# First attention layer of an eight-core transformer kernel: the causal mask as an identity product in PSUM, row maxima by pairs of heads, and a new order of work

## Chip, cores and metric

One Trainium2 chip, all 8 cores, one launch. Each core works on 2 of 16 sequences and exchanges nothing with the others. The metric is the device time of the slowest core in microseconds (us); lower is better. The engines are named as the profile names them: PE (TensorE), with its weight loads as PEld, DVE (VectorE), ACT (ScalarE), POOL (GpSimd) and SP (the queue that issues DMAs).

## What is computed

Each sequence has 256 tokens of width 128 and goes through six stages, each with a layernorm ahead of it and a residual behind it: ffn0, attn0, ffn0, ffn1, attn1, ffn1. The two ffn layers are dense sums over 8 experts with top-2 weights. The change is in attn0:

```python
scores = einsum('bhqd,bhkd->bhqk', qs, ks_full) * sem_scale \
       + einsum('bhqd,bhkd->bhqk', qg, kg_full) * geo_scale      # 16 heads, 1 null key + 256 keys
mask   = concatenate([ones((t, 1)), tril(ones((t, t)))], axis=1)  # the null key is always seen
scores = where(mask, scores, NEG)
out    = einsum('bhqk,bhkd->bhqd', softmax(scores), v_full)       # then out @ wo
```

In both kernels the null key is worked out on DVE and POOL, apart from the 256 other keys.

## The kernel before

**Two streams and an order written out.** Each core holds its two sequences as stream 0 and stream 1. For each engine a generator per stream yields after every step, and the string `TURNS[engine]` says by its digits whose step comes next: 0 and 1 are the streams, 2 and 3 are preparations that belong to no stream (on ACT 2 casts the weights of ffn0 and 3 those of ffn1; on POOL 2 is the low part of ffn1's weights). An engine runs its instructions strictly in this order, so that a step that waits holds up every step behind it. A planner wrote the strings.

**An ffn layer (`ffn_pe`, `ffn_act`, `ffn_dve`, `ffn_pool`)** has 8 or 16 steps j. `up(j)` is six products on PE, DVE scales by the expert weight (L391 or L396), ACT takes the square of the relu (L345, and L350 once more in full precision), POOL or DVE subtracts to get a low part (L368, L406), and `down(j)` is six products (L261, L262, L267). Matmul operands are split into a high and a low part of type fp32r. ffn1's raw weights come in eight pieces; ACT casts each (L1025) and POOL subtracts its low part in two halves (L1032, L1034), in turns between other steps.

**The front of attn0**, per stream: layernorm (DVE L146 to L157, PE L178, ACT copy L185), projection (PE L541), copy (ACT L634), rotary (POOL L728, DVE L796 and L799), casts of queries and keys into staging tiles (ACT L644 to L649), low parts (L510), 16 transposes on PE (L552), one copy of the queries (ACT L653) and four of the keys, one for each place of a head in its set (ACT L660). The first head's scores need the first of these four, the second the second, all others all four.

**First pass over the 16 heads.** PE writes the scores of one head into one of the stream's four PSUM banks (L561: 128 queries by 128 keys; L562: the other 128 queries by 256 keys). DVE reads them with a fused add and row maximum against an SBUF tile `mask` (L769, two instructions a head, each with a read of the accumulator behind it) and releases the bank after every head. After each half of the heads, `place_maxima` on DVE (L783, L785, L787) writes the negative maxima as two more columns of the query staging tile, PE transposes it again (L571) and ACT copies it (L664): from there on the product itself subtracts the row maximum.

**Second pass.** PE writes transposed scores (L588, L589) into a bank given by `BANK`; ACT takes the exponential of 384 columns (L683). POOL's `keep(pair)` zeroes what is above the diagonal in the two diagonal blocks with two selects (L703), and `values(j)` on PE (L534, four heads) waits for two such pairs. POOL's product of the null key (L747) runs after the sixth pair. Bank 0 of the second pass (head 14) also waits for ACT's copy of the first half of the sums (L619). Then come PE L600, DVE L849 to L855, PE L605, ACT L692, PE L610 and DVE L860, which adds to the stream's rows x.

**Order around the change.** On PE stream 0's layernorm transposes of attn0 stand ahead of stream 1's `up(3)` of ffn0, its projection behind `up(3)`, and its 16 transposes behind stream 1's whole ffn0. On ACT stream 0's copy L185 stands behind stream 1's first ffn0 step and its copies L634 behind the sixth; five of the eight casts of ffn1's weights stand ahead of stream 1's last ffn0 step, three behind it.

Of the kernel before, what the change touches and what calls it, by code (L numbers as in the profile page):

```python
# [21 lines left out]
P = 128  # L22
D = 128
T = 256
# [17 lines left out]

NULLS_AFTER = 5
# [37 lines left out]
class Link:  # L81
# [5 lines left out]
    def __call__(self, instruction):  # L87
# [8 lines left out]
        "004003333333333033333010120023000210001000201001111111111011010101100001010010100000000001011111111111111111"  # L96
        "100000010011100000001001000100101110011101101101001001101000101010000110110101001011000101101111100111000101"
        "000111000100100000010110111010100110111001111101101011110100101100001001101001001010001010110101001111011111"
        "111011111"),
    "scalar": (  # L100
        "002222020222000010010000030000331013110111111111011311001300000133111111110000000000000000000100111111101111"
        "111011110110010000100100000000011011101110111110011001100010000100010000010100100110100100111100111101011001"
        "110111001111111110111011000000000000000000000001101111111111111011111011101010000100000100010000011000011011"
        "000111011101111101111111111111"),
    "gpsimd": (
        "001000221110000022122122111120000000220022211110111110100011120001000020010110000100111111111111000001101110"
        "0010000010010111111111"),
    "tensor": (
        "000000000000120001000000000000001010000101111110101111111111111111111111100100010000001000101000110001010101"
        "001000101001000111110000111001111011011111101101110110100101000000110000000000000001000101000111111101011110"  # L110
        "111111010111100010011011000010010000001001000001000000100100110001011100110000110001100110001101111101101111"
        "110111111011101111110100100011111111000011000001000100110101010101010000010111110010010011101110111111101101"
        "110101010010010000100010000000010000100000010010010010101000111000111100110110100101111111110110011101111111"
# [370 lines left out]

def bank_read(s, h):

    return (s.for_pool, 1 + routed(h)) if h in ROUTED else (s.s2_biased, h + 1 - routed(h))


def biased_ready(s, h):  # L490

    return (s.from_pool, PAIRS + routed(h)) if h in ROUTED else (s.s2_biased, h + 1 - routed(h))
# [741 lines left out]
```

## Time and profile before

| | us |
|---|---|
| median of 3 runs | 302.72 (302.17 to 304.5) |
| the profiled execution | 302.99 |
| its span on the slowest core (core 7) | 301.3 |
| spans of the eight cores | 295.8 to 301.3 |

The profile is one execution, on its slowest core; times count from the span's start. Busy time of an engine is the time in which at least one of its instructions runs. PEclk is the granted clock of TensorE as a share of 2.4 GHz: 1.00 is 2.4 GHz, 0.50 is 1.2 GHz. Matmuls overlap in the pipeline, so that the step from one start to the next says more than a duration.

### The profile page before, as it was taken

The numbers are of one execution on the slowest core, as the hardware profiler recorded it, in microseconds if no ns is written. First come the engines' busy times: TensorE is split into PE (matmuls) and PEld (weight loads), VectorE is DVE, ScalarE is ACT, GpSimd is POOL, SyncE is SP. The second block draws the span as 40 slices with busy tenths as digits, with TensorE's granted clock in tenths as the row PEclk, the third lists the DMA queues.
The fourth block names the chain that finished last, engine by engine and source line by source line (L and its number), as shares of the span: only waits on it lengthen the run. The fifth ranks groups of instructions, "written<-read, shape, count | busy, mean of one in ns | idle before, by whom it ended". The sixth has DMA issues, their size and how long they took to land.

```text
span 301.3 us, 5928 instructions; the slowest of 8 cores (295.8 to 301.3 us)
## 1 busy us (share of the span) xinstructions
PE 258.9 (86%) x1992; PEld 231.8 (77%) x1992; DVE 223.1 (74%) x776; ACT 207.3 (69%) x401; POOL 146.3 (49%) x186
## 2 busy tenths in 40 slices
PE   2399897669978789899999999978978499999995
PEld 1289686458866479789999989847856379989995
DVE  2799976478854676788799677975887748988563
ACT  2579889947657467588678669529666857678562
POOL 1024279950599233045767577340433506528752
PEclk9999998575799977999999999975599979999999
DMA  6999930000000000000499990000000000000001
GB/s 62 336 258 236 286 54 0 1 1 2 0 3 0 2 0 1 2 0 1 71 131 132 129 102 2 0 0 1 2 0 3 1 2 0 1 2 1 2 0 38
DMA packets 15711, 14.07 MB, mean 47 GB/s; under 512 B 1520, under 2 KB 13632, under 8 KB 15680
## 3 DMA queue, kind: packets, MB, share of 16 engines
q1 hardware_dynamic: 15680, 13.68, 24.8%
q8 instruction: 16, 0.26, 0.4%
q14 instruction: 15, 0.12, 0.2%
HBM read 12.37 MB, written 1.31 MB: 45 GB/s over the span
## 4 chain that ended last, share of the span: by engine, by line
PE 57%; DVE 18%; ACT 9%; POOL 8%; issue 6%; DMA 1%; DVEq 0%; POOLq 0%; ACTq 0%
PE s_banks L237 6%; PE s_banks L267 6%; PE s_banks L239 5%; PE s_banks L238 5%; PE s_banks L262 5%; PE s_banks L261 5%; PE s_banks L534 3%; PE s_banks L588 3%; PE s_banks L562 3%; ACT s_kT L660 3%; PE s_banks L247 2%; PE s_banks L541 2%; PE s_banks L561 2%; DVE s_scaled L391 2%; PE s_banks L552 2%
## 5 line engine op out<-in xcount | busy, mean ns | idle before, releaser
L368 POOL TENSOR_TENSOR s_h_lo<-s_h,s_h_hi 128x512 fp32r<-128x512 f32 x56 | 75.9, 1365 | 76.6 <-ACT s_h L350 72.5
L345 ACT ACTIVATE s_h_hi<-s_scaled 128x512 fp32r<-128x512 f32 x96 | 59.4, 630 | 15.7 <-DVE s_scaled L396 9.4
L396 DVE SCALAR_TENSOR_TENSOR s_scaled<-s_banks,b,s_wb 128x256 f32<-128x256 f32 x128 | 54.2, 475 | 16.7 <-PE s_banks L239 13.2
L237 PE MATMUL s_banks<-s_x_hi,ffn_up_hi 128*128 128x256 f32 x192 | 58.4, 304 | 4.7 <-DVE ffn_up_lo L1034 4.1
L238 PE MATMUL s_banks<-s_x_lo,ffn_up_hi 128*128 128x256 f32 x192 | 55.7, 290 | 0.0
L239 PE MATMUL s_banks<-s_x_hi,ffn_up_lo 128*128 128x256 f32 x192 | 55.6, 290 | 0.0
L261 PE MATMUL s_banks<-s_h_hi,ffn_down_hi 128*128 128x256 f32 x192 | 50.6, 286 | 0.2 <-ACT s_h_hi L345 0.2
L262 PE MATMUL s_banks<-s_h_hi,ffn_down_lo 128*128 128x256 f32 x192 | 49.9, 282 | 0.0
L350 ACT ACTIVATE s_h<-s_scaled 128x512 f32<-128x512 f32 x76 | 47.0, 620 | 0.0
L237 PEld LDWEIGHTS s_banks<-s_x_hi,ffn_up_hi 128*128 128x128 f32 x192 | 38.1, 199 | 7.1 <-issue 4.4
L267 PE MATMUL s_banks<-s_h_lo,ffn_down_hi 128*128 128x256 f32 x192 | 38.8, 286 | 0.9 <-DVE s_h_lo L406 0.9
L238 PEld LDWEIGHTS s_banks<-s_x_lo,ffn_up_hi 128*128 128x128 f32 x192 | 38.3, 200 | 0.1
L239 PEld LDWEIGHTS s_banks<-s_x_hi,ffn_up_lo 128*128 128x128 f32 x192 | 38.2, 199 | 0.0
L261 PEld LDWEIGHTS s_banks<-s_h_hi,ffn_down_hi 128*128 128x128 f32 x192 | 36.4, 190 | 0.4 <-ACT s_h_hi L345 0.4
L262 PEld LDWEIGHTS s_banks<-s_h_hi,ffn_down_lo 128*128 128x128 f32 x192 | 36.5, 190 | 0.0
L267 PEld LDWEIGHTS s_banks<-s_h_lo,ffn_down_hi 128*128 128x128 f32 x192 | 29.4, 190 | 1.4 <-DVE s_h_lo L406 1.4
L588 PE MATMUL s_banks<-s_q2T,s_kT 128*128 128x256 f32 x64 | 22.1, 382 | 5.4 <-ACT s_oT L619 3.9
L561 PE MATMUL s_banks<-s_kT,s_qT 128*128 128x128 f32 x64 | 21.9, 342 | 5.4 <-ACT s_kT L660 2.8
L391 DVE SCALAR_TENSOR_TENSOR s_scaled<-s_banks,s_wb 128x512 f32<-128x512 f32 x32 | 21.2, 681 | 5.1 <-PE s_banks L239 3.9
L562 PE MATMUL s_banks<-s_kT,s_qT 128*128 128x256 f32 x64 | 24.6, 416 | 0.0
L769 DVE CUSTOM_DVE_ANT_0 s_junk<-s_banks,mask 128x128 bf16<-128x128 f32 x64 | 19.0, 353 | 7.0 <-PE s_banks L562 7.0
L316 ACT COPY s_wb<-s_banks 128x512 f32<-128x512 f32 x32 | 18.7, 583 | 6.6 <-PE s_banks L247 6.5
(159 smaller groups left out, 543.8 us busy)
## 6 DMA issues: line engine op xcount, KB each, us to landing
ffn_up_raw<-in_up SPq DMA_DIRECT2D x4, 512.0 KB, 12.6
ffn_down_raw<-in_down SPq DMA_DIRECT2D x4, 512.0 KB, 13.3
table_k<-curves_dram SPq DMA_DIRECT2D x16, 128.0 KB, 7.5
table_q<-curves_dram SPq DMA_DIRECT2D x16, 128.0 KB, 9.9
ffn_up_raw<-in_up SPq DMA_DIRECT2D x4, 256.0 KB, 8.2
ffn_down_raw<-in_down SPq DMA_DIRECT2D x4, 256.0 KB, 8.2
curves_dram<-s_curves SPq DMA_DIRECT2D x4, 256.0 KB, 14.1
wqkv<-in_wqkv SPq DMA_DIRECT2D x2, 192.0 KB, 4.0
```

Source lines behind the costliest of these rows:

```text
L237: mm(u, f.up_hi[:, k, :], m.x_hi[:, :], start=True, stop=False)
L238: mm(u, f.up_hi[:, k, :], m.x_lo[:, :], start=False, stop=False)
L239: last = mm(u, f.up_lo[:, k, :], m.x_hi[:, :], start=False, stop=True)
L261: mm(y, f.down_hi[:, k, :], h, start=k == 0, stop=False)
L262: mm(y, f.down_lo[:, k, :], h, start=False, stop=False)
L267: q = mm(y, f.down_hi[:, k, :], h, start=False, stop=last and i == 1 and f.b2 is None)
L345: nc.scalar.activation(m.h_hi[:, j % NH, :], m.scaled[:, j % NS, :], rounded).then_inc(s.hi_full, 1)
L350: nc.scalar.activation(m.h[:, j % NH, :], m.scaled[:, j % NS, :], rounded).then_inc(s.h_full, 1)
L368: nc.gpsimd.tensor_tensor(m.h_lo[:, j % NH, :], m.h[:, j % NH, :], m.h_hi[:, j % NH, :].bitcast(fp32), ALU.subtract).then_inc(s.lo_pool, 1)
L396: i = v.scalar_tensor_tensor(out=m.scaled[:, j % NS, k * T:(k + 1) * T], in0=s.ps[:, j % NU, k * T:(k + 1) * T], scalar=f.b1[:, 2 * j + k: ...
L562: mm(o[:, P:HC], q[:, P:T], w.kT[:, h, 0:T], start=True, stop=True).then_inc(s.s1_full, 1)
L588: mm(o[:, 0:T], w.kT[:, h, 0:P], q[:, 0:T], start=True, stop=True)
```

## The change

Only attn0 (`f.null`) is touched, and the four strings. A tile `masks` of type fp32r holds the two triangular blocks (0 and -1e30), for queries by keys and for keys by queries; it is copied from the DMA's tile once, on DVE. In each pass PE first writes, for every head, the product of the identity and that block into both diagonal blocks of the bank (256 columns, `start=True`), and the two score products add to it. DVE takes plain row maxima of two heads by one instruction for the first query tile and one for the second, and releases banks by pairs. POOL's selects are gone; `values` waits for the exponentials themselves, and DVE waits for POOL's null product before it uses it.

```diff
+    def mask_scores(bank, which):
+        masked = s.ps[:, bank, :].rearrange("p (a c) -> p a c", c=T)[:, :, 0:P]
+        mm(masked, g.ident_r[:, :], f.masks[:, which, :].unsqueeze(1).broadcast_to([P, 2, P]), start=True, stop=False, ...)
...
     def values(j):
-        if f.null:
-            pe.wait_ge(s.from_pool, 2 * (j + 1))
-        else:
-            pe.wait_ge(s.p_raw, H * b + HPS * (j + 1))
+        pe.wait_ge(s.p_raw, H * b + HPS * (j + 1))
...
         if h >= 4:
-            pe.wait_ge(s.s1_read, H * b + h - 4 + 1)
+            pe.wait_ge(s.s1_read, reads_before(f) + s1_reads(f, h - 4))
+        if f.null:
+            mask_scores(h % 4, 0)
         q, o = w.qT[:, h // HPS, :], s.ps[:, h % 4, :]
-        mm(o[:, 0:P], q[:, 0:P], w.kT[:, h, 0:P], start=True, stop=True)
-        mm(o[:, P:HC], q[:, P:T], w.kT[:, h, 0:T], start=True, stop=True).then_inc(s.s1_full, 1)
+        mm(o[:, 0:P], q[:, 0:P], w.kT[:, h, 0:P], start=not f.null, stop=True, ...)
+        mm(o[:, P:HC], q[:, P:T], w.kT[:, h, 0:T], start=not f.null, stop=True, ...).then_inc(s.s1_full, 1)
...
+        if f.null:
+            mask_scores(BANK[h], 1)
         q, o = w.q2T[:, h // HPS, :], s.ps[:, BANK[h], :]
...
-    def keep(pair):
-        pool.wait_ge(s.p_raw, 2 * pair + 2)
-        for at in (0, T):
-            d = w.probs[:, pair % NPR, :, at:at + P]
-            i = v.affine_select(out=d, in_=d, pattern=[[0, 2], [1, P]], compare_op=ALU.is_ge, fill=0.0, base=0, channel_multiplier=-1)
-        i.then_inc(s.from_pool, 1)
...
+    def pair_maxima(pair):
+        dve.wait_ge(s.s1_full, 2 * pair + 2)
+        banks, here = slice(2 * pair % 4, 2 * pair % 4 + 2), slice(2 * pair, 2 * pair + 2)
+        for t, (lo, hi) in enumerate(((0, P), (P, HC))):
+            i = v.tensor_reduce(w.top[:, t, here], s.ps[:, banks, lo:hi], AX.X, ALU.max)
+        i.then_inc(s.s1_read, 1)
...
+                v.tensor_copy(masks[:, :, :], mask[:, :, :])
```

Read against the generators, the new strings move these steps:

- PE: stream 1's ffn0 begins earlier among stream 0's. Stream 0's layernorm transposes of attn0 now stand behind stream 1's `down(4)`, its projection behind `down(5)`. Stream 1's layernorm transposes and projection stand ahead of stream 0's 16 transposes, stream 1's 16 transposes behind stream 0's sixth head of the first pass. From stream 0's second pass on, heads and `values` of the two streams alternate much as before.
- ACT: stream 0's copy L185 and its copies L634 stand behind stream 1's last ffn0 step; all eight casts of ffn1's weights stand ahead of stream 1's sixth step; stream 1's copies L185 and L634 stand ahead of stream 0's query copy.
- POOL: eight of the sixteen halves of ffn1's low parts stand among ffn0's steps (before: two); none stands between the two streams' second passes.
- DVE: stream 1's gate and first steps of ffn0 come earlier; the maxima of a pair are one step.
- SP: the order of the DMAs is the same; the mask is one tile of the same size.

## Rows read from the trace of the kernel before

**Rows 1.** The page: span, busy time by engine, the chain by engine.
```profile
span 301.3 us, 5928 instructions; the slowest of 8 cores (295.8 to 301.3 us)
...
PE 258.9 (86%) x1992; PEld 231.8 (77%) x1992; DVE 223.1 (74%) x776; ACT 207.3 (69%) x401; POOL 146.3 (49%) x186
...
PE 57%; DVE 18%; ACT 9%; POOL 8%; issue 6%; DMA 1%; DVEq 0%; POOLq 0%; ACTq 0%
```
**Rows 2.** Windows: stretch, length, busy PE, PEld, DVE, ACT, POOL; PEclk, DMA.
```profile
14.00:48.60 34.60, 31.60 (x219) 28.21 (x218) 30.56 (x82) 30.15 (x56) 15.61 (x19) 1.00 0.74 191
54.40:74.30 19.90, 15.92 (x71) 13.13 (x71) 13.18 (x80) 13.62 (x19) 10.15 (x14) 0.59 0.00 1
65.00:78.20 13.20, 12.18 (x62) 11.66 (x63) 10.82 (x69) 8.75 (x14) 2.99 (x6) 0.50 0.01 2
74.30:88.90 14.60, 12.93 (x130) 10.92 (x129) 11.26 (x68) 8.92 (x21) 10.30 (x20) 0.86 0.01 2
88.90:102.20 13.30, 11.66 (x125) 8.82 (x123) 6.49 (x21) 9.00 (x24) 10.41 (x22) 1.00 0.01 1
```
**Rows 3.** Timeline, ACT, end of stream 1's ffn0 (start, length, line).
```profile
44.56 1.03 ACT L634 ACTIVATE s_qkv<-s_banks,s_rstd 128x384 f32<-128x384 f32 x2
...
46.53 1.04 ACT L1025 CAST ffn_up_hi<-ffn_up_raw 128x1024 fp32r<-128x1024 f32 x1
...
48.00 0.62 ACT L350 ACTIVATE s_h<-s_scaled 128x512 f32<-128x512 f32 x1
```
**Rows 4.** Timeline, ACT: stream 1's own front of attn0, its first and last copy.
```profile
57.22 0.39 ACT L185 COPY s_xT<-s_banks 128x256 f32<-128x256 f32 x1
...
67.95 4.13 ACT L660 ACTIVATE s_kT<-s_banks,first 128x1024 fp32r<-128x1024 f32 x4
```
**Rows 5.** Timeline, PE: stream 0's first head of the first and of the second pass.
```profile
54.38 0.48 PE L561 MATMUL s_banks<-s_kT,s_qT 128*128 128x128 f32 x1 [1.20 <-ACT s_kT L660]
...
74.26 0.54 PE L588 MATMUL s_banks<-s_q2T,s_kT 128*128 128x256 f32 x1
```
**Rows 6.** Windows, L769 alone, stream 0's first pass: DVE busy.
```profile
54.40:74.30 19.90, 10.35 (x69) 0.59 0.00 1
```
**Rows 7.** Lines by form: POOL's selects, two DVE operations by size (count, busy, mean ns).
```profile
L703 POOL TENSOR_SCALAR_AFFINE_SELECT s_probs<-s_probs 128x256 f32<-128x256 f32 x32 | 12.5, 418 | 13.8 <-ACT s_probs L683 13.7
...
L806 DVE TENSOR_REDUCE s_null_s<-s_null_qk 128x32 f32<-128x256 f32 x2 | 0.8, 408 | 0.0
...
L391 DVE SCALAR_TENSOR_TENSOR s_scaled<-s_banks,s_wb 128x512 f32<-128x512 f32 x32 | 21.2, 681 | 5.1 <-PE s_banks L239 3.9
```
**Rows 8.** Timeline, PE: starts of neighbouring products of 256 columns, and a weight load.
```profile
34.31 0.19 PEld L238 LDWEIGHTS s_banks<-s_x_lo,ffn_up_hi 128*128 128x128 f32 x1
...
46.37 0.28 PE L261 MATMUL s_banks<-s_h_hi,ffn_down_hi 128*128 128x256 f32 x1
46.49 0.28 PE L262 MATMUL s_banks<-s_h_hi,ffn_down_lo 128*128 128x256 f32 x1
...
108.36 0.41 PE L238 MATMUL s_banks<-s_x_lo,ffn_up_hi 128*128 128x256 f32 x1
108.57 0.41 PE L239 MATMUL s_banks<-s_x_hi,ffn_up_lo 128*128 128x256 f32 x1
```
**Rows 9.** Timeline, PE: starts of neighbouring heads, first and second pass.
```profile
70.72 0.31 PE L561 MATMUL s_banks<-s_kT,s_qT 128*128 128x128 f32 x1
71.14 0.31 PE L561 MATMUL s_banks<-s_kT,s_qT 128*128 128x128 f32 x1
...
88.93 0.35 PE L588 MATMUL s_banks<-s_q2T,s_kT 128*128 128x256 f32 x1
89.18 0.33 PE L588 MATMUL s_banks<-s_q2T,s_kT 128*128 128x256 f32 x1
```
**Rows 10.** Timeline, PE: the last `values` of each stream and what they waited for.
```profile
87.77 0.86 PE L534 MATMUL s_banks<-s_probs,s_v 128*32 128x256 f32 x16 [1.30 <-POOL s_probs L703]
101.37 0.86 PE L534 MATMUL s_banks<-s_probs,s_v 128*32 128x256 f32 x16 [0.20 <-POOL s_probs L703]
```

More of the change, by code:

```diff
@@ L41 @@
 PAIRS = H // 2
-NULLS_AFTER = 5
 VALUES_LAG = 4
@@ L482, in routed, with s1_reads, reads_before @@
     return sum(x <= h for x in ROUTED)
+def s1_reads(f, h):
+    return h // 2 + 1 if f.null else h + 1
+def reads_before(f):
+    return 0 if f.null else PAIRS
 def bank_read(s, h):
@@ L535, in values @@
         i.then_inc(s.pv_done, 1)
+    def mask_scores(bank, which):
+        masked = s.ps[:, bank, :].rearrange("p (a c) -> p a c", c=T)[:, :, 0:P]
+        mm(masked, g.ident_r[:, :], f.masks[:, which, :].unsqueeze(1).broadcast_to([P, 2, P]), start=True, stop=False, skip_group_check=True)
     yield from norm_pe(nc, pe, s, g, n)
@@ L566, in attn_pe @@
         pe.wait_ge(s.slots_ready, 2 * b + half + 1)
-        pe.wait_ge(s.s1_read, H * b + H - 3 + half)
+        pe.wait_ge(s.s1_read, reads_before(f) + s1_reads(f, H - 4 + half))
         for jj in range(2):
@@ L739, in attn_pool @@
     if f.null:
-        for pair in range(PAIRS):
-            yield
-            keep(pair)
-            if pair == NULLS_AFTER:
-                yield
-                pool.wait_ge(s.for_pool, 1)
-                v.tensor_tensor(w.nulls[:, :, :, :],
-                                f.v_null[:, :].rearrange("p (h d) -> p h d", d=HD).unsqueeze(1).broadcast_to([P, ST, H, HD]),
-                                w.null_p[:, :].rearrange("p (t h) -> p t h", h=H).unsqueeze(3).broadcast_to([P, ST, H, HD]),
-                                ALU.mult)
+        yield
+        pool.wait_ge(s.for_pool, 1)
+        v.tensor_tensor(w.nulls[:, :, :, :],
+                        f.v_null[:, :].rearrange("p (h d) -> p h d", d=HD).unsqueeze(1).broadcast_to([P, ST, H, HD]),
+                        w.null_p[:, :].rearrange("p (t h) -> p t h", h=H).unsqueeze(3).broadcast_to([P, ST, H, HD]),
+                        ALU.mult).then_inc(s.from_pool, 1)
     else:
@@ L819, in attn_dve @@
     for h in range(H):
-        yield
-        if h == 0:
-            if not f.null:
+        if f.null:
+            if h % 2 == 0:
+                yield
+                pair_maxima(h // 2)
+        else:
+            yield
+            if h == 0:
                 dve.wait_ge(g.load_tables, 16 * 4 * P // COPIES)
-        maxima(h)
+            maxima(h)
         if h % HALF_HEADS == HALF_HEADS - 1:
```

50 lines of the change are left out of this document (27 added, 23 removed).

## The prediction

> **What bounds the kernel now.** I read the page first: PE is busy for 86% of the span and carries 57% of the chain that ended last, DVE 18%, ACT 9%, POOL 8% [rows 1]. That is an average over stages, so the windows come next. In the end of the first ffn layer, 14.0 to 48.6, DVE is busy for 30.6 and ACT for 30.2 of 34.6 us: both are near their limit, POOL with 15.6 is not [rows 2]. In attn0 no engine is full, but PE's clock is: 0.59 while stream 0 makes its first pass (54.4 to 74.3), 0.50 from 65.0 to 78.2 although PE is busy for 12.2 of 13.2 us there, 0.86 in stream 0's second pass and 1.00 in stream 1's [rows 2]. So part of the stage is PE at half speed, part is dependence between engines. The timeline then shows three places. While stream 1 ends ffn0, ACT already works for stream 0's attention (44.56) [rows 3], so stream 0's first head starts at 54.38, and its second pass at 74.26 [rows 5]. Stream 1's second pass starts at 88.93 [rows 9]; its last `values` ends at 101.37 + 0.86 = 102.2 [rows 10]. POOL's selects stand right ahead of both last `values`: PE waited 1.30 us and 0.20 us for them [rows 10].
>
> **The change, priced by stage.** I sum against the profiled execution, 302.99 us (span 301.3); the median of three runs lies 0.27 lower, and that is taken off at the end.
>
> *Mask products.* 2 passes x 16 heads x 2 streams = 64 products of 256 columns more on PE. The trace has the same shape and type: starts of neighbours lie 0.12 us apart at 2.4 GHz and 0.21 us at 1.2 GHz [rows 8]. The sum on PE is 7.7 to 13.4 us. What of it lies on the path is settled stage by stage below.
> The step of 0.12 us holds a weight load, for each of these products has its own: the load at 34.31 takes 0.19 us and is not added to the step [rows 8]. The Trainium skill (TensorE: Matmul & The Clock Gate, The mechanism) says that a weight load overlaps a running product only when it goes to other rows of the array, which would make the identity's load an extra; the rows speak against that. A rival below takes it up.
>
> *Row maxima.* L769 cost DVE 10.35 us for 69 instructions; four make a head, so 0.60 us a head, 1.20 a pair [rows 6]. The new pair is one reduction to 256 and one to 512 inputs. Nearest rows: a reduction over 256 inputs 0.41 us, a pass over 512 out of PSUM 0.68 [rows 7]. Together 1.09 with nothing overlapped; L769's instructions overlap by about a sixth, which gives 0.91. I take 0.95: 0.25 a pair, 4 us on DVE over 16 pairs, with 1.8 to 4.6 as bounds.
> The Trainium skill (VectorE: DVE Perf Modes, Rules for kernel authors) calls `tensor_reduce` the slowest operation of VectorE and advises against it on a hot path; here the row of the reduction (0.41 us) is no dearer than an ordinary pass. By a price at the upper end the gain is 1.8 us of DVE time, and the total hardly moves.
> Banks come free by pairs now: PE's even heads wait up to half a pair (0.5 us) longer, but four banks hold two pairs, so PE fills one while DVE reads the other. I count nothing; where DVE sets the pace, that is already in its sum.
>
> *Selects.* 32 of 0.418 us leave POOL [rows 7]. POOL is not full, so only latency counts: two selects, 0.84 us, between the last exponentials and the last `values` of each stream. The new wait of DVE on POOL's null product costs nothing: that product takes one step and now stands many heads ahead. The mask's copy on DVE is one instruction of a few tenths while DVE is near full; it goes into the uncertainty.
>
> *Order, ffn0 to the first head.* This is the term that speaks against the change. Before, stream 0's layernorm copy, projection copies, rotary and casts lay under stream 1's ffn0, and its transposes were ready when that ended. The new ACT order puts the layernorm copy behind stream 1's last activation. When is that? Before, it ends at 48.0 + 0.62 = 48.6 [rows 3]. Ahead of it three more casts of ffn1 now run (3 x 1.04 = 3.1), while stream 0's copies (0.39 + 1.03) have left: +1.7 [rows 3, 4]. Against it, ACT was idle for 34.6 - 30.15 = 4.45 us in that stretch [rows 2], which the closer interleaving of the two streams can fill. So 45.9 to 50.3; I take 48.6. From that copy on, stream 1's own front shows the way: copy at 57.22, first key copy at 67.95, a quarter of 4.13 for each of the four [rows 4]: 10.7 + 1.0 = 11.8 us. So stream 0's first head at 48.6 + 11.8 = 60.4 in place of 54.38 (57.7 to 62.1), and all keys ready at 63.5. DMAs keep their order, SP's queue is not touched; POOL's eight early halves of low parts delay its `h_lo` steps in ffn0, where POOL had slack.
>
> *First pass of stream 0.* Before, 54.38 to 74.26 [rows 5]. By DVE: of 13.18 us in the stretch 2.8 are not maxima [rows 2, 6]; with 8 pairs x 0.95 = 7.6 that is 10.4 us behind 63.5 and one head (0.4): 74.3, no change. By PE: 20 heads (14 of stream 0, 6 of stream 1) stand there. At 2.4 GHz a head takes 0.25 + 0.12 = 0.37, 7.4 in all, so DVE sets the pace. At 1.2 GHz a head takes 0.42 + 0.21 = 0.63 [rows 8, 9], 12.6 in all, and with 24 transposes of half that width (0.105 each, 2.5) 15.1: 78.6, or +4.3. The clock stood at 0.50 here before while PE was 92% busy [rows 2], so I take the middle: +2.2.
>
> *Second pass of stream 0 with the rest of stream 1's first.* Before, 74.26 to 88.93 = 14.7 us [rows 5, 9]. After, PE at full clock: 26 heads x 0.37 = 9.6, four `values` x 0.86 = 3.4 [rows 10], transposes 0.5: 13.5. The wait of 1.30 us is gone and PE is the bound: -1.2. At the clock of before (0.86) it is 15.7, +1.0. I take -0.8, since the clock rose by itself in this stage before.
>
> *Second pass of stream 1.* Before, 88.93 to 102.2 = 13.3 us. The last two selects go (-0.84); 16 mask products come (+1.9), and PE was idle for 13.3 - 11.66 = 1.6 us here [rows 2]. Between -0.84 and +1.06; I take 0.
>
> *Behind it* the order is nearly that of before, and a shift is carried through: 0, give or take 1. **Sum:** 2.2 - 0.8 + 0 = +1.4 us, 304.4 in the profile's terms, 304.1 for the median.
>
> **Rivals.** *Half clock sets the pace (slower, 309.1).* From 63.5 on PE with masks needs 0.63 us a head at 1.2 GHz against DVE's 0.48. If the clock stays down until the second pass, the first pass costs +4.3, the next stage +1.0 and the last +1.06: +6.4. For it: 13 us at 0.50 with a busy PE in this very place. Against it: more products without a pause, and the exposed front leaves fewer breaks behind 63.5. It decides when the clock rises later than about 74.
> *DVE sets the pace and ACT fills its gaps (faster, 299.0).* If the closer streams win 1.7 us more of ACT's idle time, the front moves by -1.7, the first pass follows DVE at no loss, and the other two give -1.2 and -0.84: -3.7. For it: ACT and DVE are both near full in ffn0 and have 4 us to win each. Against it: stream 0's front has no cover any more.
> *The identity's load is not hidden (slower).* Then each mask product costs another weight load; at the 0.12 step of a product 64 x 0.12 = 7.7 us, perhaps two thirds on the path, 309. The rows of ffn products speak against it.
> That the change does not do what it says is hard to see: the selects and L769 on the mask must be gone from the profile.
>
> **How the numbers follow.** About 1% (3 us) is what a measurement of this kernel can tell from no change, so 299.7 to 305.7 is the same. The forecast, within these, has 0.42; its own range is 300.7 (all terms at their lower ends with the front as taken: 0 - 1.2 - 0.84) to 305.7. Faster has 0.24 (299.0 and below). Slower has 0.34: half clock 0.29, bare load 0.05. The range 299.0 to 309.0 takes in both cases and leaves out about 0.2: a front at its lower bound of 57.7 together with all gains, and half clock in later stages.
>
> **What would show it.** Right: stream 0's first head near 60 and its second pass near 76; mask products 0.12 or 0.21 us apart from their neighbours; no wait of L534 on POOL; pairs near 0.95 us; stream 1's last `values` ending near 103.6. Wrong: a first head before 57; PEclk at 1.00 from about 65 on (the faster case) or at 0.50 beyond 78 (the slower one); a shift that arises behind attn0.

## The result and the profile after

310.3 us (median of 4 runs, 310.03 to 311.2) against 302.93 us for the kernel before in the same session: ratio 1.0242, 95% interval [1.0195, 1.0289]. The change is slower; whether by more than 2% the interval leaves open. The time lies 1.3 us above the predicted range. Medians here and below are over all executions of a kernel, while the ratios and their intervals leave out the few in which some cores ran longer at a lower granted clock, so that differences between kernels are better taken from the ratios. The profiled execution took 311.2 us, with a span of 309.4 us on core 3.

The page of the kernel after (span, busy time by engine, chain by engine), against [rows 1]:

```profile
span 309.4 us, 5930 instructions; the slowest of 8 cores (306.1 to 309.4 us)
...
PE 266.9 (86%) x2056; PEld 240.5 (78%) x2056; DVE 222.3 (72%) x681; ACT 206.6 (67%) x401; POOL 133.9 (43%) x154
...
PE 59%; DVE 19%; ACT 13%; issue 5%; POOL 1%; DMA 1%; DVEq 0%; SPq 0%; ACTq 0%; POOLq 0%
```

PE has its 64 mask products, DVE 95 instructions less, POOL 32 less; ACT has as much to do as before, but 13% of the chain in place of 9%. Windows of the kernel after, columns as in [rows 2]: ffn0 to ACT's last activation, stream 0's first pass, its second pass, stream 1's second pass.

```profile
14.00:55.80 41.80, 34.62 (x201) 31.42 (x202) 36.46 (x81) 32.24 (x58) 21.44 (x18) 0.92 0.60 155
69.00:85.40 16.40, 13.79 (x91) 12.50 (x92) 11.85 (x29) 10.06 (x14) 7.17 (x7) 0.79 0.00 1
85.40:99.40 14.00, 13.84 (x151) 11.86 (x151) 7.65 (x21) 8.76 (x21) 0.63 (x1) 1.00 0.01 2
99.40:112.40 13.00, 12.60 (x140) 10.60 (x139) 6.20 (x24) 9.22 (x25) 1.57 (x3) 1.00 0.00 1
```

The three attention stages are shorter than before (16.4, 14.0 and 13.0 us for 19.9, 14.6 and 13.3 [rows 2]). All of the loss is there when the first of them begins: ffn0 lasts 7.2 us longer, and ACT idles for 41.8 - 32.2 = 9.6 us in it (before: 4.45). The timeline of ACT names the largest of its stops (in brackets the idle time before an instruction, and its releaser), then what answers to [rows 3, 4]: last activation, stream 0's layernorm copy, its first key copy.

```profile
26.49 1.04 ACT L1039 CAST ffn_down_hi<-ffn_down_raw 128x1024 fp32r<-128x1024 f32 x1
32.33 0.37 ACT L330 CAST s_wT<-s_banks 80x256 fp32r<-80x256 f32 x1 [4.80 <-PE s_banks L283]
...
55.13 0.63 ACT L347 ACTIVATE s_h<-s_scaled 128x512 f32<-128x512 f32 x1
55.92 0.37 ACT L182 COPY s_xT<-s_banks 128x256 f32<-128x256 f32 x1 [0.16 <-PE s_banks L175]
...
67.78 1.12 ACT L673 ACTIVATE s_kT<-s_banks,first 128x1024 fp32r<-128x1024 f32 x1
```

ACT's last activation ends at 55.76 (before: 48.6). PE, first head, then a mask product (L544) and its neighbour at half and at full clock, the first head of stream 0's second pass, and the last `values`, against [rows 5, 8, 10]:

```profile
68.95 0.39 PE L544 MATMUL s_banks<-masks,ident_r 128*128 128x256 f32 x1 [1.43 <-ACT s_kT L673]
...
72.78 0.41 PE L544 MATMUL s_banks<-masks,ident_r 128*128 128x256 f32 x1
72.99 0.31 PE L572 MATMUL s_banks<-s_kT,s_qT 128*128 128x128 f32 x1
...
79.80 0.28 PE L544 MATMUL s_banks<-masks,ident_r 128*128 128x256 f32 x1
79.92 0.22 PE L572 MATMUL s_banks<-s_kT,s_qT 128*128 128x128 f32 x1
...
85.41 0.28 PE L601 MATMUL s_banks<-s_q2T,s_kT 128*128 128x256 f32 x1
...
110.73 1.54 PE L538 MATMUL s_banks<-s_probs,s_v 128*32 128x256 f32 x32
```

The first head comes at 68.95 in place of 54.38, 14.6 us later; the last `values` ends at 112.3 in place of 102.2. `values` no longer waits for POOL. The 4.80 us of ACT lead to DVE: in these rows stream 1's gate chain on DVE, then what POOL does beside it.

```profile
26.73 1.38 DVE L440 TENSOR_TENSOR s_ahead<-s_ahead,first 128x128 f32<-128x128 f32 x1
28.14 0.42 DVE L441 TENSOR_REDUCE s_rank<-s_ahead 128x16 f32<-128x256 f32 x1
28.59 0.69 DVE L442 SCALAR_TENSOR_TENSOR s_w<-s_rank,s_glog 128x16 f32<-128x16 f32 x1
29.32 1.22 DVE L450 CAST s_wparts<-s_w 128x80 fp32r<-128x80 f32 x1
30.57 1.23 DVE L451 TENSOR_TENSOR s_wparts<-s_w,s_wparts 128x80 fp32r<-128x80 f32 x1
```
```profile
26.67 1.29 POOL L365 TENSOR_TENSOR s_h_lo<-s_h,s_h_hi 128x512 fp32r<-128x512 f32 x1 [4.66 <-ACT s_h L347]
27.92 1.33 POOL L1046 TENSOR_TENSOR ffn_up_lo<-ffn_up_raw,ffn_up_hi 128x512 fp32r<-128x512 f32 x1
29.21 1.27 POOL L1048 TENSOR_TENSOR ffn_up_lo<-ffn_up_raw,ffn_up_hi 128x512 fp32r<-128x512 f32 x1
30.44 1.26 POOL L1046 TENSOR_TENSOR ffn_down_lo<-ffn_down_raw,ffn_down_hi 128x512 fp32r<-128x512 f32 x1
```

Each DVE step ends about when one of POOL's does (28.11 and 27.96, 29.28 and 29.25, 30.54 and 30.48, 31.80 and 31.70). In the kernel before the same steps stood alone and took about a fifth (there they are L443, L453 and L454):

```profile
29.70 0.28 DVE L443 TENSOR_TENSOR s_ahead<-s_ahead,first 128x128 f32<-128x128 f32 x1
...
30.68 0.20 DVE L453 CAST s_wparts<-s_w 128x80 fp32r<-128x80 f32 x1
30.91 0.24 DVE L454 TENSOR_TENSOR s_wparts<-s_w,s_wparts 128x80 fp32r<-128x80 f32 x1
```

The whole gate chain (from L429 to the end of L451) takes 2.8 us in the kernel before and 6.4 to 7.4 us on seven cores of the change. The eighth, core 7, shows the opposite. There ACT's first cast waits 3.27 us for its weights (ACT, then DVE, then POOL):

```profile
25.66 1.05 ACT L1039 CAST ffn_up_hi<-ffn_up_raw 128x1024 fp32r<-128x1024 f32 x1 [3.27 <-DMA ffn_up_raw<-in_up]
```
```profile
26.26 0.20 DVE L450 CAST s_wparts<-s_w 128x80 fp32r<-128x80 f32 x1
26.50 0.24 DVE L451 TENSOR_TENSOR s_wparts<-s_w,s_wparts 128x80 fp32r<-128x80 f32 x1
```
```profile
29.06 1.27 POOL L1046 TENSOR_TENSOR ffn_up_lo<-ffn_up_raw,ffn_up_hi 128x512 fp32r<-128x512 f32 x1
```

POOL's next steps need what ACT makes behind that cast, and so its halves begin after the gate chain, which takes 2.8 us. Core 7 starts the addition that ends stream 1's ffn0 at 56.9, the others at 58.9 to 60.7, and its span is the shortest of the eight (306.1 us).

### The profile page after: what moved, and what is told of

Read it like the earlier page. It is cut to its first block, busy times and chain, and to the rows that moved or that the text cites. A ratio compares the mean times of both kernels' runs of the same rounds, so it can differ in the third digit from the quotient of the medians.

```text
span 309.4 us, 5930 instructions; the slowest of 8 cores (306.1 to 309.4 us)
## 1 busy us (share of the span) xinstructions
PE 266.9 (86%) x2056; PEld 240.5 (78%) x2056; DVE 222.3 (72%) x681; ACT 206.6 (67%) x401; POOL 133.9 (43%) x154
## 4 chain that ended last, share of the span: by engine, by line
PE 59%; DVE 19%; ACT 13%; issue 5%; POOL 1%; DMA 1%; DVEq 0%; SPq 0%; ACTq 0%; POOLq 0%
PE s_banks L234 6%; PE s_banks L236 6%; PE s_banks L235 6%; PE s_banks L258 5%; PE s_banks L264 5%; PE s_banks L259 5%; PE s_banks L538 4%; ACT s_kT L673 4%; DVE s_scaled L388 3%; PE s_banks L544 3%; PE s_banks L601 3%; PE s_banks L573 2%; PE s_banks L550 2%; PE s_banks L244 2%; PE s_banks L175 2%
## 5 line engine op out<-in xcount | busy, mean ns | idle before, releaser
L365 POOL TENSOR_TENSOR s_h_lo<-s_h,s_h_hi 128x512 fp32r<-128x512 f32 x56 | 74.9, 1345 | 78.9 <-ACT s_h L347 74.1
L393 DVE SCALAR_TENSOR_TENSOR s_scaled<-s_banks,b,s_wb 128x256 f32<-128x256 f32 x128 | 54.9, 478 | 15.5 <-PE s_banks L236 13.2
L235 PE MATMUL s_banks<-s_x_lo,ffn_up_hi 128*128 128x256 f32 x192 | 56.9, 297 | 0.0
L236 PE MATMUL s_banks<-s_x_hi,ffn_up_lo 128*128 128x256 f32 x192 | 56.8, 296 | 0.0
L234 PEld LDWEIGHTS s_banks<-s_x_hi,ffn_up_hi 128*128 128x128 f32 x192 | 39.5, 206 | 8.1 <-issue 4.5
L235 PEld LDWEIGHTS s_banks<-s_x_lo,ffn_up_hi 128*128 128x128 f32 x192 | 39.6, 206 | 0.0
L236 PEld LDWEIGHTS s_banks<-s_x_hi,ffn_up_lo 128*128 128x128 f32 x192 | 39.5, 206 | 0.0
L388 DVE SCALAR_TENSOR_TENSOR s_scaled<-s_banks,s_wb 128x512 f32<-128x512 f32 x32 | 21.4, 682 | 8.2 <-PE s_banks L236 5.6
L544 PE MATMUL s_banks<-masks,ident_r 128*128 128x256 f32 x64 | 22.0, 344 | 3.6 <-ACT s_kT L673 3.1
L573 PE MATMUL s_banks<-s_kT,s_qT 128*128 128x256 f32 x64 | 22.9, 371 | 0.0
L601 PE MATMUL s_banks<-s_q2T,s_kT 128*128 128x256 f32 x64 | 20.9, 343 | 1.9 <-ACT s_oT L632 1.3
L778 DVE TENSOR_REDUCE s_top<-s_banks 128x2 f32<-128x256 f32 (+1 forms) x32 | 16.0, 550 | 8.2 <-PE s_banks L573 8.0
```

What stands on the lines that cost most here:

```text
L234: mm(u, f.up_hi[:, k, :], m.x_hi[:, :], start=True, stop=False)
L235: mm(u, f.up_hi[:, k, :], m.x_lo[:, :], start=False, stop=False)
L236: last = mm(u, f.up_lo[:, k, :], m.x_hi[:, :], start=False, stop=True)
L365: nc.gpsimd.tensor_tensor(m.h_lo[:, j % NH, :], m.h[:, j % NH, :], m.h_hi[:, j % NH, :].bitcast(fp32), ALU.subtract).then_inc(s.lo_pool, 1)
L388: i = v.scalar_tensor_tensor(out=m.scaled[:, j % NS, :].rearrange("p (k t) -> p k t", t=T), in0=s.ps[:, j % NU, :].rearrange("p (k t) -> p ...
L393: i = v.scalar_tensor_tensor(out=m.scaled[:, j % NS, k * T:(k + 1) * T], in0=s.ps[:, j % NU, k * T:(k + 1) * T], scalar=f.b1[:, 2 * j + k: ...
```

## Experiments

Three theories at first. 1: POOL's early halves stop DVE in ffn0. 2: the order itself costs, as stream 0's front loses its cover. 3: the mask products on PE cost. A fourth (an early cast on ACT waits for its weights, and this costs time) came from the fifth run; the expectation of e10 calls it theory 3 too. Strings are shown by their first line. "Old" and "new" order are those of the kernels before and after. The times (median us of the slowest core, ratio to the kernel before on the same chip), with four points of each profiled execution read from the timelines of all eight cores (median of the eight starts): DVE's addition that ends stream 1's ffn0, PE's first head (its first score product) of each of stream 0's passes, DVE's addition that ends stream 1's attn0.

| kernel | us | ratio, 95% interval | ffn0 | first head | second pass | attn0 |
|---|---|---|---|---|---|---|
| before | 302.93 | 1 | 51.7 | 54.4 | 74.3 | 108.5 |
| after | 310.3 | 1.0242 [1.0195, 1.0289] | 59.1 | 68.7 | 85.4 | 118.3 |
| e1 late halves | 310.54 | 1.0265 [1.0224, 1.0305] | 55.3 | 64.3 | 84.7 | 117.6 |
| e2 old order | 301.62 | 0.9961 [0.9942, 0.9981] | 52.5 | 55.6 | 75.0 | 108.8 |
| e3 order only | 309.78 | 1.0223 [1.0184, 1.0263] | 57.1 | 65.5 | 82.3 | 115.8 |
| e4 second pass only | 303.84 | 1.0024 [0.9996, 1.0053] | 51.5 | 54.3 | 74.4 | 109.3 |
| e5 DVE halves | 309.57 | 1.0216 [1.0179, 1.0254] | 55.5 | 64.7 | 81.2 | 116.7 |
| e6 old order, DVE halves | 303.55 | 1.0031 [1.0007, 1.0055] | 52.8 | 55.9 | 75.2 | 110.4 |
| e7 POOL reads | 310.1 | 1.0225 [1.0189, 1.0261] | 58.9 | 61.8 | 81.2 | 115.0 |
| e8 POOL writes | 307.81 | 1.0149 [1.0106, 1.0191] | 57.5 | 60.8 | 81.1 | 114.9 |
| e9 late casts and halves | 307.54 | 1.0149 [1.0121, 1.0176] | 56.5 | 65.2 | 81.6 | 114.8 |
| e10 old order, early casts | 306.22 | 1.0093 [1.0057, 1.0128] | 53.7 | 57.0 | 76.3 | 110.1 |
| e11 stream 0's front first | 314.15 | 1.0349 [1.032, 1.0379] | 59.1 | 71.1 | 88.8 | 121.7 |
| e12 old order, later half | 301.27 | 0.9937 [0.9909, 0.9966] | 51.8 | 55.2 | 74.7 | 108.8 |
| e13 old front, new rest | 305.07 | 1.0045 [1.0027, 1.0062] | 51.8 | 54.9 | 79.2 | 112.1 |
| e14 new front, old attn0 | 314.63 | 1.0363 [1.0316, 1.0409] | 55.9 | 64.3 | 80.0 | 113.7 |
| e15 front covered | 309.31 | 1.0192 [1.0167, 1.0218] | 58.3 | 67.1 | 83.8 | 116.9 |
| e16 masks twice | 307.52 | 1.0122 [1.0097, 1.0148] | 52.3 | 55.8 | 75.0 | 113.0 |
| e17 new front, old rest | 310.16 | 1.0239 [1.0207, 1.0271] | 56.4 | 66.1 | 82.2 | 116.0 |

### Instructions or order: e2, e3, e4, e16

e2 is the kernel after with the old strings (DVE without the second maximum of each pair, POOL without the selects), e3 the kernel before with the new strings (those steps put back), e4 the kernel before with the second pass's mask products alone.

```diff
@@ e2, DVE's string @@
-"004003333333333033333120310020121000112001100111001110010111001110011010100000010011011111111000000100010011"
+"004003333333333033333010120023000210001000201001111111111011010101100101011000000101111111111000000100111000"
@@ e3, PE's string @@
-"000000000000120001000000000000001010000101111110101111111111111111111111100100010000001000101000110001010101"
+"000000000001201000100001010011110010010010010110110110111011111101101111111000000010000110000011001100011000"
@@ e16, in mask_scores @@
-        mm(masked, g.ident_r[:, :], ...)
+        for _ in range(2):
+            mm(masked, g.ident_r[:, :], ...)
```

> All of the change's instructions (mask products, pair maxima, no selects) under the old order of all four engines, with only the dropped steps taken out of the strings. Theories 1 and 2 (order): 300 to 304. Theory 3 (mask products): 308 or more, since all 64 products are in it.

> The kernel before (DVE maxima with the mask, POOL selects) under the new order, with the selects put back where the old order had them relative to the exponentials. Theories 1 and 2: 308 to 312, the order alone costs it. Theory 3: near 303.

> Old order; the first pass as before (DVE add and maximum against the mask), the second pass with the mask product and without selects. By the stage sums: 32 products (3.8 to 6.7 us of PE) against 0.84 to 1.3 us of waits for selects in each stream; theories 1 and 2 allow 300 to 304; theory 3 puts it half way up, near 306.

> All of the change's instructions under the old order, with every mask product made twice into the same place (the second starts the sum again, so nothing else changes): 64 more products on PE. If they cost PE what the prediction said, 0.12 us at full and 0.21 us at half clock, that is 7.7 to 13.4 us of PE time, about half of it on the path: 304.5 to 308 against 301.6. Theory 3 (mask products carry the change's loss) would need more: 310 or above. If PE's idle time hides them: 301.6 to 302.5.

The new instructions under the old order are a little faster than the kernel before; the old instructions under the new order are as slow as the change. So the order costs the time, all of it. The mask products aren't free: 64 more cost 4.9 us by the ratios (1.6% of 303; 5.9 us by the medians), inside the expectation. If the first 64 cost about the same, the row maxima, the selects and POOL's lighter load together win more than that in e2; no run takes these three apart. e4 alone shows no gain.

### POOL's halves: e1, e5, e6, e12, e7, e8

e1 moves the eight early halves on POOL to behind stream 1's front. e5 and e6 give eight halves to DVE behind its last maxima, under the new and the old order. e12 moves one half (old order) from stream 0's placing of maxima to behind its null product. e7 and e8 put eight instructions of about 1.2 us, whose results nothing uses, on POOL in ffn0 (old order): subtractions, which read SBUF, or memsets, which only write.

```diff
@@ e1, POOL's string @@
-"010022220122221100000012112122112220100100011120001000000001100101001111111111110000011011100010000001110101"
+"010001110000001211212211222222222220100100011120001000000001100101001111111111110000011011100010000001110101"
@@ e5 and e6, a part 5 on DVE for the last four pieces of ffn1's weights @@
-                    + [prepare(), split_lo(dve, v, f0), constants()])
+                    + [prepare(), split_lo(dve, v, f0), constants(), split_lo(dve, v, f1, 4, 8)])
@@ e12, POOL's string @@
-"001000221110000022122122111120222220101000111200010000200101100001001111111111110000011011100010000010010111"
+"001000221110000022122122111102222220101000111200010000200101100001001111111111110000011011100010000010010111"
@@ e7, a part 3 on POOL (e8: nc.gpsimd.memset of 1280 columns) @@
+                nc.gpsimd.tensor_tensor(f1.down_hi[:, -4:, :], read, read, ALU.subtract).then_inc(const_ready, 1)
```

> The changed kernel, with one edit in POOL's string: the eight halves of ffn1's low parts that stood among ffn0's steps go behind stream 1's front of attn0. Theory 1 (while POOL subtracts those halves, DVE instructions with two SBUF operands stand still until POOL's instruction ends; stream 1's gate chain then takes 6.4 us instead of 2.8, ACT waits 4.8 us for it and PE falls to 1.2 GHz): the gate chain takes about 3 us again, stream 1 leaves ffn0 near 53 instead of 60, and the time is 303 to 305. Theory 2 (the order of the two streams itself, with stream 0's front bare, costs it): 308 to 310. Theory 3 (the mask products on PE cost it): 310, as before the edit.

> The change as it is, but POOL makes only eight of the sixteen halves of ffn1's low parts, beside stream 1's front and stream 0's first pass; DVE makes the other eight itself behind stream 1's last maxima, where it has idle time. Nothing of POOL runs beside the gate chain in ffn0, nor beside the first step that places the maxima. Theory 1 (POOL's halves stop DVE, and the run with late halves only moved the stop to the placing of the maxima, where three instructions took 3.5 us in place of 0.5): the gate chain stays at 2.7 us, stream 1 leaves ffn0 near 55, the three placing instructions take 0.5 us, stream 0's second pass starts near 80.5 in place of 85.4, and the whole time is 4.9 us below that of the change: 305.4 (304.5 to 306.5). Theory 2 (the order alone, with or without locks): 309 to 311, as with late halves. What is left above the old order (301.6) is in either case the order's own.

> All of the change's instructions under the old order, and the last eight halves of ffn1's low parts on DVE behind stream 1's last maxima, in place of POOL. Theory 1: stream 1's first placing of maxima, 2.9 us beside POOL's halves before, takes 0.55, and stream 0's one copy of the maxima 0.2 in place of 1.2; PE is full there for a part of the time, so only a part counts: 300.0 to 301.6, against 301.6 for the same without this edit. Theory 2: 301.6, no difference.

> All of the change's instructions under the old order, and POOL's one half that runs while DVE places stream 0's first maxima moved behind stream 0's null product. Theory 1: the placing takes 0.55 in place of 1.8 us and stream 0's second pass starts up to 1 us earlier; 300.6 to 301.4 against 301.6. Rival (PE at half clock sets the pace there): no difference, 301.3 to 302.

> All of the change's instructions under the old order, and eight more subtractions of 128x512 on POOL in ffn0, four behind its second step of stream 0 and four behind its first step of stream 1, where the change's order has its early halves; their results are not used. Theory 1: DVE's instructions with two operands in SBUF stand until POOL's end, stream 1's gate chain takes about 6 us in place of 2.7, and stream 1 leaves ffn0 at 55 to 57 in place of 52.6; whole time 304 to 307. Theory 2: POOL has room there, 301.6 to 302.5.

> As the run with eight more subtractions, but each is a memset of about the same length (1.2 us), which reads nothing; results are not used either. If theory 1 is right in that DVE and POOL contend for reads, DVE's instructions with two operands in SBUF keep their lengths of before (0.28 us in the gate chain), and the time is within 1.5 us of 301.6. If it is only POOL's own steps that come late behind the extra work, this run is as slow as the one with subtractions (304 to 307).

e1: stream 1 leaves ffn0 3.8 us earlier (theory 1 wanted 7), and the time stays the same, where theory 1 wanted 303 to 305. The moved halves meet DVE's next such steps: DVE and POOL of e1 where stream 0's maxima are placed.

```profile
73.96 1.14 DVE L791 TENSOR_TENSOR s_top<-s_top,s_null_s 128x16 f32<-128x16 f32 x1
75.14 1.20 DVE L793 TENSOR_SCALAR s_q_stage<-s_top 128x16 fp32r<-128x16 f32 x1
76.37 1.19 DVE L795 SCALAR_TENSOR_TENSOR s_q_stage<-s_top,s_q_stage 128x16 fp32r<-128x16 f32 x1
```
```profile
73.80 1.27 POOL L1046 TENSOR_TENSOR ffn_up_lo<-ffn_up_raw,ffn_up_hi 128x512 fp32r<-128x512 f32 x1
75.03 1.27 POOL L1048 TENSOR_TENSOR ffn_up_lo<-ffn_up_raw,ffn_up_hi 128x512 fp32r<-128x512 f32 x1
76.26 1.26 POOL L1046 TENSOR_TENSOR ffn_down_lo<-ffn_down_raw,ffn_down_hi 128x512 fp32r<-128x512 f32 x1
```

Three steps of 0.2 us take 1.2 us each. e5 frees both places, and stream 0's second pass starts 4.2 us earlier than in the change; yet the time falls by 0.7 us only, where theory 1 wanted 4.9. A part is of its own making: DVE's extra work comes ahead of stream 0's output, and from stream 0's second pass to stream 1's end of attn0 e5 takes 35.5 us where the change takes 32.9. e6 shows the same under the old order, 1.9 us slower than e2 where a gain was expected. The find of this run was another stop, on its slowest core. ACT of e5:

```profile
26.57 1.05 ACT L1039 CAST ffn_up_hi<-ffn_up_raw 128x1024 fp32r<-128x1024 f32 x1 [4.88 <-DMA ffn_up_raw<-in_up]
```

The new order puts the first cast of ffn1's weights ahead of an activation, and there the weights have not landed. ACT's queue stands behind it. Over the eight cores of e5 this wait is 0 to 4.88 us, in the change 0 to 3.27 us. What the wait costs is another matter. The core with 4.88 us leaves ffn0 at 56.5, the four without a wait at 55.3 to 56.2, and one of these has the same span within 0.1 us (308.5 against 308.6). In e1 ACT stands 2.2 to 2.4 us for stream 1's gate on the three cores without a wait for weights, and on the others the two waits together come to 2.0 to 4.0 us: for the most part ACT waits for its weights in a time in which it would stand anyway. So the rest of e5's shortfall is not explained by this wait.

e7 and e8: both extra loads slow the kernel, so POOL had no room in ffn0: its own `h_lo` steps stand behind them (on the slowest core of e8 PE waits 2.0 us for one of them, in e2 for none). DVE beside the subtractions (e7), then beside the memsets (e8):

```profile
28.19 1.06 DVE L1133 TENSOR_SCALAR bqkv<-bqkv 128x128 f32<-128x128 f32 x1
29.49 1.15 DVE L413 TENSOR_TENSOR s_x_lo<-s_xT,s_x_hi 128x256 fp32r<-128x256 f32 x1
30.56 1.75 DVE L403 TENSOR_TENSOR s_h_lo<-s_h,s_h_hi 128x512 fp32r<-128x512 f32 x1
```
```profile
28.71 1.26 DVE L1133 TENSOR_SCALAR bqkv<-bqkv 128x128 f32<-128x128 f32 x1
28.84 1.27 DVE L412 CAST s_x_hi<-s_xT 128x256 fp32r<-128x256 f32 x1
30.14 0.42 DVE L413 TENSOR_TENSOR s_x_lo<-s_xT,s_x_hi 128x256 fp32r<-128x256 f32 x1
30.49 0.68 DVE L403 TENSOR_TENSOR s_h_lo<-s_h,s_h_hi 128x512 fp32r<-128x512 f32 x1
```

Beside reads, steps with two operands in SBUF stand; beside writes they don't, but casts and operations with a scalar do. So the expectation for the operands held, and the ones for the times fell: e8 was to come within 1.5 us of e2 and is 6.2 us slower, e7 was to take 304 to 307 and takes 310.1. The gate chain takes 2.8 us on all cores of e8; in e7 it takes 4.3 on six cores, where about 6 were expected, and 2.8 on the other two, the slowest among them, where it had slipped behind the extra work. By the ratios e7 costs 8.0 us over e2 and e8 still 5.7, so most of the cost of both is not the stop of steps with two operands; POOL's own late steps are a cause that the rows show, and what the memsets stop on DVE comes on top.

e12 is the fastest kernel of the study, and its interval lies below the kernel before. That it beats e2 is not shown, as the intervals overlap, and 301.27 does not decide between its two expectations.

### ACT's casts: e10, e9

e10 is e2 with ACT's first two casts of ffn1's weights where the new order has them. e9 is the change with its first three casts later and, on POOL, no half in ffn0 (eight by stream 1's front, eight behind stream 0's null product; this string is not shown).

```diff
@@ e10, ACT's string @@
-"002222020222000010010000030000331013110111111111011311001300000133111111110000000000000000000100111111101111"
+"002222020222000010301300000000031013110111111111011311001300000133111111110000000000000000000100111111101111"
@@ e9, ACT's string @@
-"002222020222000100130310301010131030301101011130311111100100110000011111110000000000000000001000111111110111"
+"002222020222000100101001031013310330301101011130311111100100110000011111110000000000000000001000111111110111"
```

> All of the change's instructions under the old order, with one edit: ACT's first two casts of ffn1's weights stand where the change has them, ahead of and behind stream 0's fourth step of ffn0. Theory 3 (a cast that waits for its load holds up all of ACT, and the core whose load lands last sets the time): on some cores ACT stands 1 to 4 us on the DMA of the weights, on others not at all, and the time is 303.5 to 306 against 301.6 without the edit. Rival (the casts are only moved, two us of work earlier instead of later): 301 to 302.

> The change's order with both disturbances taken out of ffn0: ACT's first three casts of ffn1's weights stand some steps later (so that their loads have landed), and of POOL's halves eight stand beside stream 1's front and the first pass, eight behind stream 0's null product, where the next step that DVE could be stopped in has slack. Theory 2 (what the new order costs by itself, because stream 0's front lost its cover): stream 1 leaves ffn0 at 54.5 to 55.5 on every core, stream 0's second pass starts near 80.5, stream 1 leaves attn0 at 113.5 to 115.5, whole time 304.5 to 306.5, still above the kernel before. Theory 1 with the waits for loads (the two disturbances are the whole loss): stream 1 leaves attn0 near 109, whole time 301 to 302.5.

e10: two casts moved cost 4.0 us by the ratios (4.6 by the medians), slightly over the expected end. On the slowest core of its profile:

```profile
23.77 1.05 ACT L1039 CAST ffn_up_hi<-ffn_up_raw 128x1024 fp32r<-128x1024 f32 x1 [1.66 <-DMA ffn_up_raw<-in_up]
```

Five of eight cores wait, up to 1.66 us, and the profile shows only 1.3 us of loss at the end of attn0. The five leave ffn0 at 53.2 to 54.9, the three that don't wait at 53.3 to 54.1, against 52.5 in e2. So early casts under the old order cost time, but that it is the wait which costs it is not shown; where the rest lies is open.

e9 takes out POOL's halves and the waits for weights: 307.54, 2.8 us below the change, 1 us above what theory 2 expected (stream 1 leaves ffn0 1 us later, too), and far above the 302 that the disturbances alone would have left. It still costs 1.5% over the kernel before. What is left in ffn0 shows on ACT of e9:

```profile
24.61 0.63 ACT L347 ACTIVATE s_h<-s_scaled 128x512 f32<-128x512 f32 x1
29.18 0.37 ACT L330 CAST s_wT<-s_banks 80x256 fp32r<-80x256 f32 x1 [3.93 <-PE s_banks L283]
```

ACT stands 3.9 us on all eight cores until stream 1's gate is ready, though the chain takes only 3.5 to 3.75 us (a step of POOL's own `h_lo` still stops it). In the kernel before and in e2 ACT works for stream 0 and casts weights in that time, and the same step has no wait on any core. Moving the three casts away has bared this stop: e1, which leaves them in place, ends ffn0 1.2 us earlier than e9.

### Front and rest: e13, e17, e14, e15, e11

e13 is e2 up to the end of stream 1's front, and the new order from there. e17 is the counterpart, e9's front and the old order of the rest; e14 was meant as that, but left POOL in the new order, which spoils its time behind attn0. e15 is e9 with stream 0's layernorm copy and projection moved back among stream 1's last activations, e11 the change with stream 0's transposes and copies ahead of stream 1's.

```diff
@@ e13, PE's string against e2 @@
-"000000000000120001000000000000001010000101111110101111111111111111111111100100010000001000101000110001010101"
+"000000000000120001000000000000001010000101111110101111111111111111111111100100010000001110000011001100011000"
@@ e14 and e17, PE's string against e9 @@
-"000000000001201000100001010011110010010010010110110110111011111101101111111000000010000110000011001100011000"
+"000000000001201000100001010011110010010010010110110110111011111101101111111000000010000000000101000110001010"
@@ e15, ACT's string against e9 @@
-"002222020222000100101001031013310330301101011130311111100100110000011111110000000000000000001000111111110111"
+"002222020222000100101001031013310330301101011130311011011100110000011111110000000000000000001000111111110111"
@@ e11, ACT's string against the change @@
-"002222020222000100130310301010131030301101011130311111100100110000011111110000000000000000001000111111110111"
+"002222020222000100130310301010131030301101011130311111100100000001111111110000000000000000001000111111110111"
```

> All of the change's instructions; the old order up to the end of stream 1's front of attn0, the change's order from there on (POOL's remaining halves behind stream 0's null product). Theory 2 (what the new order costs, it costs ahead of the first head): 300.5 to 302.5, like the old order throughout (301.6). Rival (the order within and behind attn0 costs too): 304 to 307.

> As the run with new front and old attn0, but POOL too has the old order from stream 0's null product on (in that run it kept the new one, and its steps behind attn0 stood in the way of the others': stream 1's end of attn0 was at 113.6, near the 114.3 of the new order throughout, and 4.4 us were lost only after it). Theory 2 (what the order costs, it costs ahead of and in attn0, wherever the rest comes from): stream 1 leaves attn0 near 113.6, whole time 305 to 308. Rival (the old order's rest gives the front's loss back): 302 to 304.

> The counterpart: the change's order with the two disturbances taken out of ffn0 (late casts, late halves) up to the end of stream 1's front, the old order from there on. Theory 2: 306 to 308.5, like the new order throughout with the same edits (307.5). Rival: 302 to 304.

> As the run with late casts and late halves, and stream 0's layernorm copy and projection copies on ACT, with their products on PE, moved ahead of stream 1's last two and last activations of ffn0, so that a part of stream 0's front lies under stream 1's ffn0 again. Theory 2 (the loss is the lost cover): first head 1.0 to 2.0 us earlier, whole time 305.5 to 306.8 against 307.5. Rival (stream 1's end of ffn0 comes later by as much, and it sets the rest): 307.0 to 308.0.

> The change, with stream 0's 16 transposes on PE ahead of stream 1's layernorm transposes and projection, and stream 0's copies of queries and keys on ACT ahead of stream 1's two copies. Theory 2 with the front's inner order as a part of it (stream 0's staging tiles are ready at 62.6, but PE is behind stream 1's projection until 65.6): first head at 65.5 to 66.5 in place of 69.2, second pass 1.5 to 3 us earlier, whole time 308 to 309.5. Rival (stream 1's later front takes it back): 310 to 311.

Together with e2 and e9 these make a square (us): old front and old rest 301.62, old front and new rest 305.07, new front (as in e9) and old rest 310.16, new front and new rest 307.54. By the ratios, the new front costs 8.4 us where the old rest follows, and the new rest gives 2.7 of it back; after the old front the new rest costs 2.5 (e13 came out as its rival said; its first pass takes 24.3 us in place of e2's 19.4). So theory 2 holds for the larger part, but not as "all ahead of the first head": each half of the order is worse beside the other order's partner. e17 came out 2 us above its expectation, e14 more than 5 us above its own.

e15 and e11 were meant to give stream 0's front back, and both failed: each is slower than even its rival allowed (309.31 for 307 to 308, 314.15 for 310 to 311). ACT of e15:

```profile
52.37 0.37 ACT L182 COPY s_xT<-s_banks 128x256 f32<-128x256 f32 x1 [2.21 <-PE s_banks L175]
```

The copy moved ahead waits 2.21 us, because stream 0 itself leaves ffn0 only at 49.1, and stream 1's activations wait behind it. In e11 (ACT, then PE) stream 1's copy stands behind four key copies, and stream 0's first head behind stream 1's projection, which waits for that copy:

```profile
67.81 0.39 ACT L182 COPY s_xT<-s_banks 128x256 f32<-128x256 f32 x1
```
```profile
68.25 2.93 PE L550 MATMUL s_banks<-wqkv,s_xT 128*128 128x384 f32 x4 [4.03 <-ACT s_xT L182]
70.41 0.99 PE L544 MATMUL s_banks<-masks,ident_r 128*128 128x256 f32 x1
```

## Why the prediction was wrong

**The step that failed** is the one called "Order, ffn0 to the first head": first head at 60.4 (57.7 to 62.1), measured 68.95. Three of its parts were too small.

- "ACT was idle for 4.45 us ..., which the closer interleaving of the two streams can fill". It filled nothing: ACT's idle time in the stretch grew to 9.6 us, and to 6.8 even in e9, where it stands 3.9 us for stream 1's gate with no other step to do first. In e9 the last activation of the slowest core ends at 52.4, 3.8 later than the 48.6 taken and 2.1 beyond the upper bound. What interleaving does is seen in stream 0: it left ffn0 at 34.2 before and leaves it at 49.2 in e9, so that its front, which lay under 17 us of stream 1's ffn0, has 7.7 us of it left.
- "POOL's eight early halves ... delay its `h_lo` steps in ffn0, where POOL had slack", costed at nothing. They stop DVE's gate chain (6.4 us for 2.8), and ACT behind it. ACT's last activation ends at 55.76 in the change: 3.4 us more than in e9. Without the halves alone (e1) stream 1 leaves ffn0 3.8 us earlier. The early casts on ACT, counted at their 3.1 us of work, wait for loads on some cores, but that these waits add to the time is not shown: the core that waits longest in the change leaves ffn0 first.
- The front from ACT's copy to the first head: 11.8 taken, 13.0 measured (55.92 to 68.95). PE makes stream 1's projection (from 63.44) ahead of stream 0's transposes (from 65.59); that this is why it took longer is not shown, as e11, which turns the two round, has its first head later still (71.1).

**The terms behind it** came out near: stream 0's first pass 60.4 to 76.5, 16.1 us, measured 16.2 (69.18 to 85.41); the next stage 13.9, measured 14.0; stream 1's second pass 13.3, measured 12.9; mask products 0.12 and 0.21 us from their neighbours; pairs: 9.6 us of L778 for ten pairs in the first pass, 0.96 against 0.95. That the first pass agrees proves less than it seems: under the old order the same instructions make it in 19.4 us (e2) against 19.9 before, where the prediction would have added 2.2 for the masks. "Behind it 0, give or take 1" was a gain of 1.9 (197.1 us from the last `values` to the end, before 199.0); but these are two different cores, and on the eight cores before the time from stream 1's attn0 to the end spreads from 187.3 to 192.9 us.

**The rivals.** Half clock to the second pass: the clock stood at 0.50 from 72 to 76, at 0.99 from there, and at 0.79 over the stage; that the time came near its 309.1 (just outside the range that was to take it in) is chance, as the loss lies ahead of the first head. The bare load of the identity: the step of 0.12 us excludes it. DVE setting the pace with ACT's gaps filled: the gaps grew. None of the signs listed as wrong was the one that came, a first head after 62.

That the order speaks against the change, and by which place, was seen; its price was taken at 6.0 us where it is 14.6. The clue was in the trace before: L783 takes 0.17 us with POOL idle (at 73.04) and 0.38 us beside a select (at 79.70).

## What to carry to other kernels

Price a closer interleaving of two streams by when the first of them leaves the stage, for that is when its next stage can begin under the other; idle time of a near-full engine is no reserve unless the row names what would fill it. A step moved forward in an engine's queue is to be held against the landing of its data on all cores, and a wait that a trace shows is a loss only if the engine would not have stood there anyway. An engine with idle time is not free for more work where its neighbour's instructions stop beside it, or where its own next steps then come late.

## What the hardware showed

- DVE stands until POOL's instruction ends, or the other way round: 0.28 us became 1.38, 0.20 became 1.22 beside POOL's subtractions, and a half of POOL's took 1.74 in place of 1.27 in the change at 46.04. The reduction (L441, 0.42) and scaling out of PSUM (L388, 0.68) keep their lengths. The Trainium skill (SBUF — State Buffer, Who interferes with whom) says that two inputs in SBUF contend with a POOL instruction that reads SBUF, not with one that only writes; that copies, casts and `tensor_scalar` can contend with POOL; that the loser is blocked to the other's end; and that reductions never contend. The rows of the change, e7 and e8 agree on each of these.
- ffn1's first weights landed at different times on the eight cores of one execution: in the change the first cast started between 22.73 and 25.66 (each core counted from its own start), and on the three cores where it waited it waited 0.25, 0.69 and 3.27 us. A late landing is not always a loss: the core with 3.27 us was the fastest of the eight.
- The clock followed the stops: 0.50 in the change from 32 to 36, behind the gate chain's stop, in which PE was busy for 1.9 of 4 us (28 to 32); through both second passes it was 1.00.
